# Gated cross-attention and experts on one core: 64-row score and maxima matmuls, moved steps, and values copied by ScalarE

## The edit

1. `KS` holds the keys once, without the cleared half. Score and maxima matmuls take 64 partitions (rows 64r to 64r+63) for head r, where they took all 128; the maxima units are planned two at a time, one of each r.
2. The value units add their bias on TensorE, by a matmul of a row of ones with the row `bv_r`, and ScalarE copies the bank to `V`, where VectorE added the bias.
3. ScalarE's two passes that cleared the other head's rows are gone; VectorE's clearing of `QS` comes before the first statistics.
4. Steps have other places: the maxima of the last batch's groups, the second norm (`input_slot`), the rank unit, the last batch's first statistics, the inverse deviations, and some DMA jobs.

```diff
-        KS = sb("KS", [P, H // 2, 2, S], F16)
+        KS = sb("KS", [P, H // 2, S], F16)
...
         def input_slot(b):
-            return projected_slot(b) + (1.8 if b >= B - 2 else 2.3)
+            return projected_slot(b) + (2.5 if b >= B - 2 else 3.4)
...
         def rank_slot(b):
-            return gate_slot(b) + (1.1 if b >= B - 2 else 1.7)
+            return gate_slot(b) + (1.1 if b >= B - 2 else 1.5)
...
         def max_slots(q):
...
+            if q >= NG * (B - 1):
+                first = NG * TT * (B - 1) - 8.5 + 3.4 * (q - NG * (B - 1))
+                return first, first + 3.3
             return TT * q - 7.5, TT * q - 3.5
...
                 for n in range(TT * G):
-                    place(first + (last - first) * n / (TT * G), "max", b, g, n // G, n % G)
+                    place(first + (last - first) * (n - n % 2) / (TT * G), "max", b, g, n // G, n % G)
...
         def copied(unit):

-            return unit[0] in ("xt", "at", "xt2")
+            return unit[0] in ("xt", "at", "xt2", "v")
...
-                    when = TT * q - (11.95 if g == NG - 1 else 10.8) if b else g - NG - 2
+                    when = TT * q - (11.95 if g == NG - 1 else 11.4 if b == B - 1 and g == 2 else 10.8) if b else g - NG - 2 + (g >= 2)
...
-                    jobs.append((placed_slot(q) if q else -3.5, 1, maxima, b, g))
+                    jobs.append((placed_slot(q) if q else -4.2, 1, maxima, b, g))
...
             def copy_unit(u):

                 act.wait_ge(s_fill, number[u] + 1)
+                if u[0] == "v":
+                    b = u[1]
+                    if b == 0:
+                        act.wait_ge(s_vone, 1)
+                    if b >= 2 and u[2] == 0:
+                        act.wait_ge(s_pv, SLOTS * (b - 1))
+                    nc.scalar.activation(V[:, b % 2, 2 * u[2]:2 * u[2] + 2, :, 0:DH], WB[:, number[u] % NB, :].rearrange(
+                        "p (t h d) -> p t h d", t=2, h=H), ACT.Copy).then_inc(s_copied, 1)
+                    return
...
-            other_head_rows(0)
             scale_weights(1, s_wk)
             first_deviation(0, TT)
             scale_weights(0, s_wq)
-            other_head_rows(1)
...
-            norms = {int(input_slot(b) - 0.2): b for b in range(B - 1)}
+            norms = {int(projected_slot(b) + 1.5): b for b in range(B - 1)}
...
             nc.vector.memset(PV[:, :], 0.0).then_inc(s_pz, 1)
+            for r in range(2):
+                nc.vector.memset(QS[64 * r + 32:64 * r + 64, :, :], 0.0).then_inc(s_qpad, 1)
             dve.wait_ge(s_x0, 16)
             stats(0, TT, s_stats)
-
-            def pad_queries(r):
-
-                nc.vector.memset(QS[64 * r + 32:64 * r + 64, :, :], 0.0).then_inc(s_qpad, 1)
-
-            pad_queries(0)
...
                 if n and order[n - 1] == ("mt", 0, 0):
+                    stats(TT * (B - 1), TILES, s_stats)
                     other_preparations()
-                    inverse_deviation(TT, TILES, s_sqrt, 2)
                 for b1 in range(1, B):
                     if n == unit_after(prepared(b1) + 0.1):
+                        if b1 == 1:
+                            inverse_deviation(TT, TILES, s_sqrt, 2)
                         normalise(b1, s_xn)
                 for b1 in range(B - 1):
-                    if n == unit_after(input_slot(b1) - 0.3):
+                    if n == unit_after(input_slot(b1) - 0.7):
                         second_normalise(b1)
-                if u == ("q", 0, 0):
-                    pad_queries(1)
...
-                early_stats = [("v", 0, 0), ("v", 0, 1), ("max", 0, 0, 0, 0)]
+                early_stats = [("v", 0, 0), ("v", 0, 1)]
...
-                    for tt in range(2):
-                        last = nc.vector.tensor_tensor(
-                            V[:, b % 2, 2 * u[2] + tt, :, 0:DH], src[:, D * tt:D * (tt + 1)].rearrange("p (h d) -> p h d", h=H),
-                            bv_b[:, :].rearrange("p (h d) -> p h d", h=H), ALU.add)
...
                         for k in range(KD):
-                            last = nc.tensor.matmul(dst[:, D * tt:D * (tt + 1)], c32[:, k, tok], w32[:, 2, k, :],
-                                                    start=(k == 0), stop=(k == KD - 1))
+                            nc.tensor.matmul(dst[:, D * tt:D * (tt + 1)], c32[:, k, tok], w32[:, 2, k, :],
+                                             start=(k == 0), stop=False)
+                        last = nc.tensor.matmul(dst[:, D * tt:D * (tt + 1)], one_row[:, :], bv_r[:, :], start=False, stop=True)
...
-                    last = nc.tensor.matmul(dst, QS[:, pair, P * tt:P * (tt + 1)],
-                                            KS[:, pair, r, :], start=True, stop=True)
+                    head = slice(64 * r, 64 * (r + 1))
+                    last = nc.tensor.matmul(dst, QS[head, pair, P * tt:P * (tt + 1)],
+                                            KS[head, pair, :], start=True, stop=True)
...
                 for r in range(2):
-                    last = nc.tensor.matmul(SC[:, n % 2, r, :], KS[:, 2 * g + pp, r, P * st:P * (st + 1)],
-                                            QS[:, 2 * g + pp, :], start=True, stop=True)
+                    head = slice(64 * r, 64 * (r + 1))
+                    last = nc.tensor.matmul(SC[:, n % 2, r, :], KS[head, 2 * g + pp, P * st:P * (st + 1)],
+                                            QS[head, 2 * g + pp, :], start=True, stop=True)
```

More of the change, by code:

```diff
@@ L60, in program @@
         ident = sb("ident", [P, P], F32)
-        pad = sb("pad", [P, 1], F32)
         WE = sb("WE", [P, NE, 6, KD * HID], F16)
@@ L67, in program @@
         bq_s = sb("bq_s", [P, 2, 2], F32)
-        bv_b = sb("bv_b", [P, D], F32)
+        bv_r = sb("bv_r", [1, D], F32)
+        one_row = sb("one_row", [1, P], F32)
         bo_b = sb("bo_b", [P, D], F32)
@@ L174, in program @@
         s_vone = sem("value_ones_set")
+        s_one = sem("row_of_ones_made")
         s_qpad = sem("query_rows_padded")
-        s_pad = sem("zero_made")
         s_kpad = sem("key_rows_padded")
-        s_zpad = sem("other_heads_rows_cleared")
         s_wscale = sem("key_and_query_weights_scaled")
@@ L361, in _ @@
             sp.dma_start(X[:, TT:TILES, :], xr[:, TT:TILES, :]).then_inc(s_x, 16)
-            for t, v in ((bv_b, bv), (bo_b, bo)):
-                sp.dma_start(t[:, :], v.rearrange("(a n) -> a n", a=1).broadcast_to([P, D])).then_inc(s_small, 16)
+            sp.dma_start(bv_r[:, :], bv.rearrange("(a n) -> a n", a=1)).then_inc(s_small, 16)
+            sp.dma_start(bo_b[:, :], bo.rearrange("(a n) -> a n", a=1).broadcast_to([P, D])).then_inc(s_small, 16)
             sp.dma_start(g32[:, :, :], gate.rearrange("(k p) n -> p k n", p=P)).then_inc(s_gate, 16)
@@ L374, in stack @@
                     sp.wait_ge(*(s_qpad, 2) if t == 0 else (s_kpad, 2))
-                    sp.wait_ge(s_zpad, 2)
                 if g == 0:
@@ L381, in stack @@
                         rows = slice(64 * r + DH * o, 64 * r + DH * (o + 1))
-                        to = QS[rows, 2 * g:2 * g + 2, :] if t == 0 else KS[rows, 2 * g:2 * g + 2, r, :]
+                        to = QS[rows, 2 * g:2 * g + 2, :] if t == 0 else KS[rows, 2 * g:2 * g + 2, :]
                         sp.dma_start(to, nat[DH * i:DH * i + DH, t, part, :, :]).then_inc(s_stack[g], 16)
@@ L470, in _ @@
             pool.dma_start(c32[:, :, :], ctxT[0].rearrange("(k p) s -> p k s", p=P)).then_inc(s_ctx, 16)
-            nc.gpsimd.memset(pad[:, :], 0.0).then_inc(s_pad, 1)
+            nc.gpsimd.memset(one_row[:, :], 1.0).then_inc(s_one, 1)
             step(nc.gpsimd.memset(ident[:, :], 0.0))
@@ L477, in pad_keys @@
             def pad_keys(r):
-                nc.gpsimd.memset(KS[64 * r + 32:64 * r + 64, :, r, :], -MSCALE).then_inc(s_kpad, 1)
+                nc.gpsimd.memset(KS[64 * r + 32:64 * r + 64, :, :], -MSCALE).then_inc(s_kpad, 1)
                 pool.wait_ge(s_kpad, r + 1)
@@ L642, in high_part @@
                 nc.scalar.activation(part_stage(n), part_stage(n), ACT.Copy, scale=WSCALE).then_inc(s_w16, 1)
[L644 to L650, removed]
             def scale_weights(t, loaded):
@@ L1080, in unit @@
                         pe.wait_ge(s_w2, 16 * 2)
+                        pe.wait_ge(s_small, 16 * 4)
+                        pe.wait_ge(s_one, 1)
                     for tt in range(2):
```

## The computation

```python
# x (4, 512, 256), ctx (4, 512, 256), 16 heads of 16, 8 experts of hidden size 512, all f32
def attention(x_to, x_from):                      # x_to = layernorm(x)
    q = einsum('btf,hfd->bhtd', x_to, Wq) + bq
    k = einsum('bsf,hfd->bhsd', x_from, Wk) + bk
    v = einsum('bsf,hfd->bhsd', x_from, Wv) + bv
    attn = softmax(einsum('bhtd,bhsd->bhts', q, k) / sqrt(16))
    out = einsum('bhts,bhsd->bhtd', attn, v)      # heads side by side
    return out @ Wo.T + bo

def experts(x):                                   # x = layernorm of the sum below
    top2 weights, indices = top_k(x @ gate, 2);  weights = softmax(top2 weights)
    y_n = (silu(x @ w0[n]) * (x @ w1[n])) @ wo[n]
    return sum of weights[n] * y_n over the two chosen n

x = x + tanh(g_xattn) * attention(layernorm(x), ctx)
x = x + tanh(g_ffn) * experts(layernorm(x))
```

## Baseline

| | us |
|---|---|
| median of 3 runs (590.98 to 592.68) | 591.8 |
| the profiled execution's own time | 591.21 |
| its span, first to last instruction | 589.5 |
| TensorE matmul busy | 492.2 |
| VectorE busy | 388.1 |
| ScalarE busy | 267.9 |
| GpSimd busy | 225.9 |

### One profiled run, no edit

How to read it: one execution, slowest core, us unless ns; L and a number is a source line. 1 busy time by engine, 2 the same in 40 slices (tenths; PEclk the granted TensorE clock), 3 DMA queues, 4 the chain that set the end, 5 groups by cost and what they waited for, 6 DMA issues and landing times.

```text
span 589.5 us, 9074 instructions
## 1 busy us (share of the span) xinstructions
PE 492.2 (83%) x2730; PEld 243.8 (41%) x2730; DVE 388.1 (66%) x859; ACT 267.9 (45%) x325; POOL 225.9 (38%) x187
## 2 busy tenths in 40 slices
PE   4668999989887679978866965789899999999993
PEld 2312334333443223433222411246556666666662
DVE  6998797967768667778946670047856655666551
ACT  7204666965657465675735635623412222222220
POOL 7220342322304433312441061323565766545533
PEclk9856999989989889998979878989989999999998
DMA  8331114321322441323242105123245543434322
GB/s 264 113 92 60 36 52 135 102 72 37 100 75 95 63 65 36 97 75 99 56 71 71 38 1 37 19 71 71 49 36 38 73 75 55 60 50 72 55 30 35
DMA packets 35229, 40.23 MB, mean 68 GB/s; under 512 B 12624, under 2 KB 28816, under 8 KB 35184
## 3 DMA queue, kind: packets, MB, share of 16 engines
q0 software_dynamic: 12544, 24.95, 21.5%
q1 hardware_dynamic: 22640, 14.71, 10.0%
HBM read 23.25 MB, written 10.02 MB: 56 GB/s over the span
## 4 chain that ended last, share of the span: by engine, by line
PE 36%; DMA 19%; DVE 17%; issue 15%; POOL 5%; SPq 3%; ACT 2%; POOLq 1%; DVEq 0%; ACTq 0%
DMA out<-E,filled 13%; PE PV L1161 8%; PE WB L1091 7%; PE SC L1147 6%; DVE mx L953 4%; PE WB L1077 4%; SPq L383 3%; DMA WE<-nat 3%; PE WB L1112 3%; POOL E L570 2%; POOL out L583 2%; DMA WE<-small 2%; DVE nat L939 2%; DVE nat L938 2%; PE WB L1084 1%
## 5 line engine op out<-in xcount | busy, mean ns | idle before, releaser
L953 DVE TENSOR_REDUCE mx<-WB 128x1 f32<-128x512 f32 x256 | 164.0, 682 | 40.5 <-PE WB L1091 40.2
L680 ACT ACTIVATE E<-SC 128x1024 f32<-128x1024 f32 x128 | 126.1, 1021 | 96.5 <-PE SC L1147 96.1
L1091 PE MATMUL WB<-KS,WE 128*128 128x512 f16 x256 | 101.7, 423 | 39.7 <-DVE mx L953 15.9
L512 POOL TENSOR_TENSOR WE<-stage,WE 128x1024 f16<-128x1024 f32 x24 | 51.0, 2124 | 187.2 <-ACT stage L642 169.0
L1147 PE MATMUL SC<-WE,KS 128*128 128x512 f16 x256 | 83.1, 414 | 10.8 <-DMA WE<-small 8.9
L583 POOL DMA_INDIRECT out<-E,filled x39 | 61.8, 1585 | 71.3 <-ACT E L711 56.7
L1091 PEld LDWEIGHTS WB<-KS,WE 128*128 128x128 f16 x256 | 23.7, 102 | 127.8 <-DVE mx L953 59.8
L1161 PE MATMUL PV<-E,V 128*17 128x512 f32 x512 | 72.3, 639 | 0.6 <-ACT E L680 0.6
L704 ACT ACTIVATE E<-SC 128x512 f32<-128x512 f32 x39 | 23.3, 597 | 92.8 <-PE SC L1048 92.7
L1046 PE MATMUL SC<-WE,nat 128*128 x156 | 60.5, 388 | 5.4 <-DVE nat L1006 5.1
L1047 PE MATMUL SC<-WE,nat 128*128 x156 | 60.5, 388 | 0.0
(11 more groups left out here) (149 smaller groups left out, 727.2 us busy)
## 6 DMA issues: line engine op xcount, KB each, us to landing
stage<-in_w POOLq DMA_DIRECT2D x16, 512.0 KB, 4.2
stage<-in_wo POOLq DMA_DIRECT2D x8, 512.0 KB, 4.4
KS<-nat SPq DMA_DIRECT2D x96, 32.0 KB, 2.1
WE<-nat SPq DMA_DIRECT2D x96, 32.0 KB, 2.0
c<-in_ctxT POOLq DMA_DIRECT2D x4, 512.0 KB, 4.6
out<-X SPq DMA_DIRECT2D x4, 512.0 KB, 3.1
rows_by_token<-xn SPq DMA_DIRECT2D x4, 512.0 KB, 2.8
X<-in_x SPq DMA_DIRECT2D x1, 1536.0 KB, 10.6
```

What stands on the lines that cost most here:

```text
L512: nc.gpsimd.tensor_tensor(WE[:, e, 2 * m + 1, :], part_stage(n), WE[:, e, 2 * m, :], ALU.subtract).then_inc(s_wsplit, 1)
L680: nc.scalar.activation(E[:, n % 4, :, :], SC[:, n % 2, :, :], ACT.Exp, scale=SCORE_SCALE).then_inc(s_exp, 1)
L953: last = nc.vector.reduce_max(mx[:, g % 2, tt, (j % 2) * 2 + j // 2:(j % 2) * 2 + j // 2 + 1], src, AX_X)
L1091: last = nc.tensor.matmul(dst, QS[:, pair, P * tt:P * (tt + 1)], KS[:, pair, r, :], start=True, stop=True)
```

## A guess before measuring

The prediction took TensorE's fixed order to set attention's pace. Gains of 13 us from overlapping pairs, 5 at the start, 2 from values and 5 at the end sum to 25 us, from 591.8 to 567 us, between 551 and 583.

## On the chip

Faster: a run takes 0.54% less time than it did.

| | before | after |
|---|---|---|
| median of 20 runs, us | 592.51 (588.99 to 596.85) | 588.74 (585.12 to 594.57) |
| ratio, 95% interval | | 0.9946 (0.9923 to 0.9969) |
| the profiled execution's own time, us | 591.21 | 588.69 |
| its span, us | 589.5 | 587.0 |
| mean granted TensorE clock | 0.930 | 0.909 |

The kernel became faster by 0.5%, where 4.2% was forecast. Medians take in every run; a ratio leaves out the runs that lie more than 1.5% above the fastest of their kernel, and so is not exactly that of two medians. The last two rows come from the starts of the 128 exponential passes (L680 in both kernels) and from the stretches in which the trace records the granted clock as 0.5. The 64 slots took 326.5 us before and 325.4 us after.

What follows compares the result with a forecast made beforehand.

Steps and rivals of the forecast that it cites:

- the 64-partition matmuls: Attention's maxima and score matmuls: pairs on two array halves take up to half of 73 us from the chain; 13 us kept.
- The prediction's first step: In attention, a maxima or score pair on the two array halves, each into its own bank, would overlap.
- The step that failed: Of about 73 us of maxima and score matmuls on attention's chain, up to half would go; 13 us counted as gain.
- VectorE's maxima: In attention, VectorE still reduces 256 tiles at 682 ns, 164 us, so most of the overlap's saving is not kept.
- The start: Start: one 1.76 us clearing and two 0.76 us additions leave the chain, statistics move behind the first maxima; 5 us together.
- Values without VectorE: Later value additions, six of about 0.8 us, leave VectorE; one-row matmuls and ScalarE's copies give part back; 2 us net.
- The end: Last group's maxima come about 3.5 slots earlier, so the 9.61 us DMA no longer holds the scores; 5 us.
- The rival: Half-array pairs run one after the other, denser maxima hold VectorE's order; about 596 us; chance of slower 0.05.
- "Faster": The whole kernel gets faster than before, chance 0.92, against 0.03 for no change and 0.05 for slower.

## Looking back

### Why the prediction was wrong

The change made the kernel 0.5% faster (592.5 to 588.7 us, ratio 0.9946 with an interval of 0.9923 to 0.9969); 567 us, 4.2% faster, had been forecast.

**The main cause: the 64-partition matmuls, which were to bring 13 us, bring nothing that can be measured.** With that part alone on the kernel before, the time was 593.3 us beside 591.8 (ratio 1.002, 0.9975 to 1.0067). With the 128-partition matmuls put back into the kernel after, it was 590.0 us, ratio 0.9947, the same as with the change whole. The prediction's first step, that the pairs overlap, held for most of them: four in five score pairs and 72 of the 128 maxima pairs start about 4 ns apart, where score matmuls over 128 partitions start 216 ns apart, and maxima and scores are busy 140.1 us instead of 184.8. The Trainium skill, "TensorE: Matmul & The Clock Gate", Part 3, says that matmuls in different row groups run concurrently with starts about 4 ns apart, and the trace agrees. The step that failed is that of the 73 us which maxima and scores held on the chain of waits, up to half would go and 13 us be kept. The chain did lose that share: between 50 and 340 us they fell from 68 to 42 us. But none of it was kept. The time went to three places, of which the prediction named only the first:

- *VectorE's maxima.* Their share of the chain rose from 5.3% to 10.3% over 50 to 340 us: TensorE now reaches a bank sooner and waits for the reduction of the old one. It is 10.3% with the 64-partition part alone too, and 5.2% with 128 partitions put back. When half of each reduction was taken away, the kernel after gained 18 us and before 14. With that, the 64-partition kernel took 571.0 us and the 128-partition one 576.0, with intervals that overlap. So this is part of the answer, of a size that the runs leave open.
- *TensorE's clock.* In every comparison the kernel with 64-partition matmuls ran at the lower clock: 0.891 against 0.930, 0.908 against 0.943, 0.917 against 0.945. The time at 1.2 GHz within attention rose from 47.8 to 74.7 us between before and after, and was 41.0 us with 128 partitions put back. At 1.2 GHz all of TensorE's work is slower, also what the change left alone: a value matmul takes 593 ns at 2.4 GHz and 1037 to 1057 at 1.2, and all of them together 72.3 us before, 76.6 after, 80.2 with the 64-partition part alone and 70.0 with 128 partitions in the kernel after. Beside the kernel with 128 partitions put back, the kernel after wins 7 us up to the eighth of the sixteen groups of attention, where the clocks of both are 0.94 to 0.97. In the next four groups it gives back 6, at 0.83 and 0.86 against 1.00 and 0.97. Among runs of the same kernel 0.01 of clock goes with 3.5 to 6.2 us, so 0.035 would be about 12 us; that is an estimate, and from the time spent at 1.2 GHz it can be 17 us at most. The prediction put this at nothing without a reason, though 0.93 stood in its own row of stretches. That the lower clock caused the loss is argued from these numbers and not shown by a run that changes the clock alone.
- *Changes of form.* Each step between a matmul on all 128 rows and one on 64 takes TensorE about 95 ns more than a step between two full ones: from a transposition to a score matmul 205 ns where it was 109. The kernel after has 101 of them within attention, up to 10 us (an estimate).

How much each of the three took stays open, and so does why the clock fell. The Trainium skill, "TensorE: Matmul & The Clock Gate", in its table "Why this matters for your kernels", warns of idle gaps between bursts of matmuls that bring the clock down. Most of the falls within attention come right behind such gaps, of 1.1 us or more in these traces, but not all: at 180 us the clock of the kernel after fell with TensorE busy for all of the 3 us before. Nor does idle time rank the kernels: between 50 and 350 us TensorE rested for 48.0 us in after and 50.8 in before, and after had the lower clock. Falls with no gap over 0.4 us before them are seen only in traces with 64-partition matmuls (two in after, two with that part alone, one with the moved load), in none with 128. Whether the overlapping pairs themselves lower the clock was not tested.

**The start: 5 us forecast, 2.6 us seen.** The first exponential came at 47.4 us instead of 50.0. The additions left the chain as forecast, but the two clearings of 1.76 us only moved to its front, where they delay the first statistics from 4.37 to 6.02 us, since the first rows had already arrived before they end; and the maxima then wait 1.79 us for the stacking DMAs, a limit that had been hidden. One small VectorE step behind the first statistics (L742) also takes 2.43 us instead of 0.47; it is as slow in every trace with the clearings in front, and why is open. This term was mis-sized.

**Values without VectorE: 2 us forecast.** No run takes this part alone, and the trace speaks against a gain. The one-row matmuls, with which TensorE now adds the bias, are busy for 11.1 us (32 records), where VectorE's 16 additions of 0.42 us were 6.7. Between 50 and 340 us they stand on the chain with about 6 us, where the additions stood with two pieces of 0.75. All that is not the 64-partition part brings 0.5% together (the kernel with 128 partitions put back), which is about 3 us.

**The end: 5 us forecast.** The 9.61 us DMA of the last maxima indeed holds nobody any more, and the last group but one went from 23.4 to 9.9 us. Part of that was only moved: the eleventh to thirteenth groups, where the maxima of the last batch now stand closer together, took 78.1 us instead of 66.0. The expert weights' last load, issued at 354.0 us as before (353.9), was now needed at 352 instead of 369: ScalarE waited 12.2 us for it with the last exponentials behind it, and the last group took 23.3 us instead of 10.8. At the start of the last group the kernel was 16.2 us ahead, at its last exponential 3.7. With the load moved in front of the eight scatters that held it, the kernel took 582.3 us, 6.4 us less. The forecast looked at the first waiter on a crowded stretch of DMA and not at the second.

The rival, pairs that run one after the other and about 596 us, did not come. "Faster", given a chance of 0.92, was right by 0.5%, and by luck as far as the pairs go: the gain came from the smaller terms and not from the one that carried the forecast.

### What to carry to other kernels

A cut of one engine's work pays only if the engine it hands to is ready sooner; look at who refills the banks before counting the cut. Where an engine's clock moves between two levels, price the same work at both: a shorter TensorE can end in the same time at a lower clock, and the granted clock in the profile, compared between the two kernels, shows it at once. Half-array matmuls that stand among full ones pay at each change, here about 0.1 us, so group them before counting their overlap. When a wait at the end of a stage is removed, look for every other consumer in the same stretch whose data is issued no earlier than before: here it took back 12.5 of the 16.2 us by which attention was ahead, and removing it gave the kernel 6.4.

### What was not expected of the hardware

- The clock moved with the form of the score and maxima matmuls: the three pairs of kernels that differ in 64 or 128 partitions, and in what belongs to that, had with 64 partitions median clocks lower by 0.039, 0.035 and 0.028.
- Changing between 128-row and 64-row matmuls has a price: from the last transposition of maxima to the next score matmul it took 109 ns where both are full, and 205 where the score matmul has 64 rows. The Trainium skill, "TensorEngine Tiling (Array Packing)", Key Properties, says that a change of the tiling mode drains TensorE, and the trace agrees. From a value matmul to the next maxima matmul it took 525 ns in both forms.
- A load of 512 KB that was issued behind eight scatters of entries of a few bytes took 10.2 us, and 3.9 us when it was issued ahead of them.
